# VectorE takes three pieces of batch 1's start-up in another order: the second relu half's low part last

## The edit

On VectorE, `hidden_low(0, 1)` moves from ahead of `keys_low(1)` and `weigh_values(1)` to behind them. No instruction is added or taken out, and no other engine's list is touched.

```diff
             dve.tensor_scalar(gates[:, 1:2], gates[:, 2:3], 0.5, None, ALU.mult).then_inc(dve_const, 1)
-            hidden_low(0, 1)
             keys_low(1)
             weigh_values(1)
+            hidden_low(0, 1)
             dve.wait_ge(dve_const, 4)
```

## What the kernel has to compute

```python
emb  = layernorm(x) + ctx
k, v = emb @ wk + bk, emb @ wv + bv
ek   = exp(k - max(k, axis=time))
den  = ew @ ek                   # ew = exp of the banded bias, less its row maximum
num  = ew @ (ek * v)
attn = (sigmoid(emb @ wq + bq) * num / den) @ wo + bo
a    = layernorm(attn + emb)
ff   = relu(a @ w1 + b1) @ w2 + b2
x1   = x + tanh(g_xattn) * layernorm(ff + a)
# then x1 + tanh(g_ffn) * sigmoid(xr @ W_r) * (relu(xk @ W_k)**2 @ W_v)
```

## The kernel as it stood

| | before |
|---|---|
| median of 3 runs | 486.41 us (486.39 to 486.46) |
| the profiled execution's own time | 485.78 us |
| its span | 484.1 us |
| TensorE matmul busy | 456.2 us, 94% |
| VectorE busy | 391.7 us, 81% |
| ScalarE busy | 239.2 us, 49% |
| GpSimd busy | 257.2 us, 53% |

### One profiled run, no edit

How to read it: one execution, slowest core, us unless ns; L and a number is a source line. 1 busy time by engine, 2 the same in 40 slices (tenths; PEclk the granted TensorE clock), 3 DMA queues, 4 the chain that set the end, 5 groups by cost and what they waited for, 6 DMA issues and landing times.

```text
span 484.1 us, 8157 instructions
## 1 busy us (share of the span) xinstructions
PE 456.2 (94%) x3068; PEld 413.4 (85%) x3068; DVE 391.7 (81%) x725; ACT 239.2 (49%) x367; POOL 257.2 (53%) x234
## 2 busy tenths in 40 slices
PE   7889989899999999999999999999999998989775
PEld 7779779789889998989889998989889987979765
DVE  4998859987959987798959987798949974795967
ACT  3582662655374544755374544755363535356323
POOL 2574843663497356853497356853494257551520
PEclk9999999999999999999999999999999999999969
DMA  8730310101002200112002200110001100020002
GB/s 261 262 130 26 129 45 2 43 28 62 0 1 88 87 2 1 43 55 78 0 1 89 87 3 1 43 60 29 0 2 43 45 2 0 25 64 1 2 0 87
DMA packets 21894, 23.35 MB, mean 48 GB/s; under 512 B 992, under 2 KB 20960, under 8 KB 21856
## 3 DMA queue, kind: packets, MB, share of 16 engines
q1 hardware_dynamic: 20768, 21.26, 13.5%
q10 hardware_dynamic: 1088, 1.57, 1.0%
HBM read 18.64 MB, written 4.19 MB: 47 GB/s over the span
## 4 chain that ended last, share of the span: by engine, by line
PE 50%; issue 15%; DVE 14%; POOL 14%; ACT 4%; DMA 2%; ACTq 0%; POOLq 0%; DVEq 0%
PE ps L1160 46%; DVE y L626 5%; POOL hid_lo L224 3%; POOL xk_lo L224 2%; PE ps L1166 2%; DVE xk L694 2%; POOL a_rows L411 1%; DMA hid<-in_wo 1%; PE ps L1175 1%; DVE y L623 1%; POOL x_beta L411 1%; DVE hid_lo L775 1%; POOL emb L411 1%; ACT xk_hi L991 1%; DMA x_in<-in_x 1%
## 5 line engine op out<-in xcount | busy, mean ns | idle before, releaser
L1160 PE MATMUL ps<-w_hi,hid_hi 128*128 128x256 f32 x320 | 80.0, 289 | 3.0 <-DVE y L633 1.7
L1160 PE MATMUL ps<-w_lo,hid_hi 128*128 128x256 f32 x320 | 78.3, 280 | 0.0
L775 DVE SCALAR_TENSOR_TENSOR hid_lo<-ps,neg_b,hid 128x512 fp32r<-128x512 f32 x64 | 44.0, 738 | 42.1 <-ACT hid L1036 42.1
L1160 PEld LDWEIGHTS ps<-w_hi,hid_hi 128*128 128x128 f32 x320 | 60.1, 188 | 6.4 <-DVE y L633 4.2
L1160 PEld LDWEIGHTS ps<-w_lo,hid_hi 128*128 128x128 f32 x320 | 60.5, 189 | 0.2
L626 DVE RECIPROCAL y<-y 128x512 f32<-128x512 f32 x16 | 53.6, 3353 | 0.5
L1030 ACT ACTIVATE hid_hi<-ps,b 128x512 fp32r<-128x512 f32 x64 | 40.4, 685 | 25.9 <-PE ps L1160 25.9
L1160 PE MATMUL ps<-a_hi,w_hi 128*128 128x512 f32 x128 | 50.8, 397 | 0.8 <-ACT a_hi L1019 0.8
L1160 PE MATMUL ps<-a_hi,w_lo 128*128 128x512 f32 x128 | 50.8, 396 | 0.0
L1160 PE MATMUL ps<-w_hi,hid_lo 128*128 128x256 f32 x320 | 45.7, 285 | 3.5 <-DVE hid_lo L775 2.3
L224 POOL TENSOR_TENSOR ev_lo<-res,ev_hi 128x1024 fp32r<-128x1024 f32 x8 | 19.1, 2385 | 51.2 <-ACT ev_hi L979 51.2
(11 more groups left out here) (218 smaller groups left out, 1287.5 us busy)
## 6 DMA issues: line engine op xcount, KB each, us to landing
x_in<-in_x SPq DMA_DIRECT2D x8, 512.0 KB, 4.2
emb<-in_ctx SPq DMA_DIRECT2D x8, 512.0 KB, 3.5
x_beta<-in_x SPq DMA_DIRECT2D x8, 512.0 KB, 3.6
out<-out_sb SPq DMA_DIRECT2D x7, 512.0 KB, 2.9
hid<-in_w SPq DMA_DIRECT2D x2, 512.0 KB, 7.0
x<-in_pos ACTq DMA_DIRECT2D x1, 512.0 KB, 5.0
out_sb<-in_pos ACTq DMA_DIRECT2D x1, 512.0 KB, 6.7
x<-in_w SPq DMA_DIRECT2D x1, 512.0 KB, 3.9
```

Of the source, the lines that this page charges most:

```text
L775: dve.scalar_tensor_tensor(out=tile(hid_lo[q % 2], b, T), in0=bank(HP[q], b), scalar=neg_b1[:, m:m + 1], in1=tile(hid[q % 2], b, T), op0=A ...
L1160: return pe.matmul(o, s, m, start=start, stop=stop, skip_group_check=True)
```

## Timing with the edit

Run time stayed within half a per cent, down by 0.39%.

The changed kernel takes 484.71 us (median of 22 readings, 483.52 to 486.28), and the kernel before, read beside it, 486.44 us (22 readings, 484.72 to 488.35). The ratio is 0.9961, 95% interval 0.9948 to 0.9974. That is 1.9 us less, with an interval of 1.3 to 2.5 us (the ratio isn't that of the two medians, which are 1.73 us apart).

What follows compares the result with a forecast made beforehand. The prediction took TensorE's wait for VectorE's keys' low part as the bound where the change acts. Of 2.34 us idle about 1.15 is won, so 486.41 - 1.15 = 485.26, called 485.3 us, range 484.8 to 486.2.

Steps and rivals of the forecast that it cites:

- VectorE's new order: VectorE: keys' low part from about 63.2 to 64.4, weighting to 65.5, relu low parts 65.4 to 66.8, half a microsecond later.
- The wait that comes back: TensorE before the transposes of the keys' sums: of 2.34 us idle about 1.15 us won, the rest waits for the relu.
- The shift reaches the end whole: After the transposes: ScalarE's copy, VectorE's next subtraction and all behind them come 1.15 us sooner, to the end.
- The strongest way to slower, one more slice at a low clock: TensorE's clock: one more 12.1 us slice at 0.6 speed loses about 4 us, giving about 489.3 us; slower by over 0.2%: 0.05.
- 486.41 - 1.15 = 485.3, with 484.8 as the lower end: Whole kernel: time before less the won 1.15 us gives 485.3 us, range 484.8 to 486.2; faster by over 0.2%: 0.64.

Runs made afterwards that it cites:

- the change, second trace: The changed kernel timed once more with no edit, against the kernel before: median 483.84 us in 12 readings, ratio 0.9964.

## Review

### Why the prediction was right about the path and wrong about the size

The main cause of the measured gain, for 1.16 us of its 1.9, is that VectorE makes the keys' low part as soon as their high part exists, in time in which it used to wait for ScalarE's shifted relu, so that TensorE, which waited 2.34 us for that low part, now waits 1.25 us for the relu's low part instead. Moving the keys' low part alone, with the weighting left behind, brought the transposes of the keys' sums 1.67 us forward and the lowest reading down to 483.22 us from 484.73; moving the weighting alone left the wait at 2.35 us and the lowest reading at 484.74; and a further VectorE instruction of 1.14 us behind the weighting (the filler) put the changed kernel's lowest reading back to 484.85. Eight traces, cut into three stretches that begin where `ek_hi` (the keys' high part) starts, show it, in us:

| kernel | `ek_hi` starts | from there to the transposes | from them to the last reciprocal | from it to the end of the span |
|---|---|---|---|---|
| before | 62.13 | 5.93 | 329.4 | 86.6 |
| before, second trace | 61.11 | 5.93 | 329.4 | 86.6 |
| before, TensorE kept busy in its wait | 62.24 | 5.94 | 329.3 | 86.6 |
| only the weighting ahead | 61.19 | 5.94 | 329.4 | 86.6 |
| the change with the filler | 61.18 | 5.89 | 330.2 | 86.7 |
| the change | 62.90 | 4.77 | 329.3 | 86.7 |
| the change, second trace | 61.24 | 4.76 | 329.4 | 86.6 |
| only the keys' low part ahead | 61.27 | 4.26 | 329.5 | 86.6 |

Point by point:

- **VectorE's new order.** The prediction had the keys' low part begin 1.07 us after `ek_hi` begins and the relu's low parts 3.27 us after it. Measured: 63.94 - 62.90 = 1.04 us and 66.21 - 62.90 = 3.31 us. Right.
- **The wait that comes back.** It foresaw that TensorE would run on through the low products and then stop for the relu, at the wait ahead of the transposes, and that of 2.34 us about 1.15 us would be won. The trace shows a remaining wait of 1.25 us and the transposes 1.16 us sooner. Right.
- **The shift reaches the end whole.** The prediction moved ScalarE's copy of the sums and VectorE's next subtraction forward by the same 1.15 us and then everything behind them. Counted from `ek_hi`, the subtraction came 68.97 - 62.13 = 6.84 us after it before and 68.59 - 62.90 = 5.69 us now. The last two columns are the same for before and after within 0.1 us, 329.4 and 86.6 us: nothing downstream gives time back, and nothing adds any. The lowest readings differ by 484.72 - 483.52 = 1.20 us in the first comparison and by 484.73 - 483.68 = 1.05 us in the second. Right.
- **The strongest way to slower, one more slice at a low clock.** The prediction priced one more slice of 12.1 us at 0.6 of full speed at about 4 us (12.1 x 0.4 is 4.8). No trace shows such a slice beyond the one that the page of the kernel before already has. The clock did fall for 3 to 4 us between 24.5 and 28 us in the changed kernel's first trace, and that cost 0.77 us. Such a fall belongs to an execution: the second trace of the same kernel has none there, and it lies ahead of every reordered instruction, so it was no effect of the change.
- **486.41 - 1.15 = 485.3, with 484.8 as the lower end. This step failed.** The forecast was the median of three readings of the kernel before less the part of the wait that is won. That term of 1.15 us was measured as 1.9 us (1.3 to 2.5), although the restart of TensorE that it stands for did come 1.16 us sooner. The sum treated the time of before, three readings within 0.07 us, as one number that the shift is taken from. It is the middle of a spread: 22 readings of the same kernel run from 484.72 to 488.35 us. The measured difference is that of two such spreads, and the range left only 0.5 us below the forecast for it. By the lowest readings an undisturbed execution gained 1.05 to 1.2 us; the other 0.7 us is that the changed kernel's readings lay nearer to their own lowest value.

One part of the spread can be read from two traces of the kernel before alone, where `ek_hi` starts 1.02 us apart. ScalarE, VectorE and GpSimd in the start-up of the slower of the two, in the order of the timelines:

```profile
12.84 1.06 ACT L945 ACTIVATE w_hi<-hid 128x1024 fp32r<-128x1024 f32 x1 [0.24 <-DMA hid<-in_wo]
...
13.93 2.07 DVE L609 TENSOR_TENSOR w_lo<-hid,w_hi 128x1024 fp32r<-128x1024 f32 x1 [0.35 <-ACT w_hi L945]
15.92 1.21 DVE L564 TENSOR_REDUCE pos_nmax<-x 128x2 f32<-128x1024 f32 x1
...
13.87 1.05 POOL L461 TENSOR_SCALAR_AFFINE_SELECT out_sb<-out_sb 128x1024 f32<-128x1024 f32 x1
```

And of the quicker:

```profile
12.46 1.05 ACT L945 ACTIVATE w_hi<-hid 128x1024 fp32r<-128x1024 f32 x1
...
13.54 1.42 DVE L609 TENSOR_TENSOR w_lo<-hid,w_hi 128x1024 fp32r<-128x1024 f32 x1
14.88 1.21 DVE L564 TENSOR_REDUCE pos_nmax<-x 128x2 f32<-128x1024 f32 x1
...
13.84 2.03 POOL L461 TENSOR_SCALAR_AFFINE_SELECT out_sb<-out_sb 128x1024 f32<-128x1024 f32 x1
```

In the slower execution a weight landed so late that ScalarE waited for it. VectorE's subtraction of that weight began 0.39 us later, and it then took 2.07 us instead of 1.42. In the quicker one it was rather GpSimd's mask beside it that was stretched, to 2.03 us from 1.05. Together this moved the start of VectorE's next reduction by 1.04 us, and with it what follows. The Trainium skill ("SBUF — State Buffer", section "Who interferes with whom") says that a VectorE instruction with two SBUF inputs and a GpSimd instruction that reads SBUF exclude each other, and that the order of issue decides which of them is held up. The trace agrees: in the slower execution GpSimd's mask started first (13.87 against 13.93) and VectorE was stretched, in the quicker one VectorE started first (13.54 against 13.84) and GpSimd was. Added to this come falls of the clock, of 0.8 us each in the two traces that show one in the start-up or just behind it, that of the changed kernel and that with the filler. What the slowest readings of the kernel before are made of, up to 3.7 us above its lowest, no trace shows.

Whether the change makes such disturbances rarer, or the draws only fell so, stays open. The mean reading less the lowest one of the same kernel was 1.8, 1.6, 1.9 and 1.4 us in the four sets of the kernel before, and 1.1 and 0.7 us in the two sets of the changed one. Of 86 readings of the kernel before 32 lie over 2.3 us above the lowest of their set, and of 34 of the changed kernel only 2, which speaks for a real difference. But it doesn't go with the shorter wait: with the filler (idle 2.40 us) the mean less the lowest was 0.7 us, with TensorE kept busy in the wait (idle 0.76 us) 1.3 us, with the weighting alone ahead (idle 2.35 us) 1.1 us, and with the keys' low part alone ahead (idle 0.77 us) 0.1 us, and of the 34 readings of the three kernels among these that start the transposes no sooner than before, only 3 lie so high.

Nor does the difference need a change at all: these three kernels and the kernel before, timed against itself, came out at 0.9985 to 0.9989, each with 1 inside its interval (two and two of them share their readings of the kernel before). Measured from there and not from 1, the changed kernel's 0.9961 and 0.9964 are 1.0 to 1.4 us less, which is the earlier restart. So the other 0.7 us is most likely a matter of how the baseline's readings fell; it isn't shown.

### What to carry to other kernels

When an engine idles for an input and the next instruction on its list already has its own, look at what waits for that next one: here the swap was worth the difference between the old wait's end and the next wait's end, 1.16 us of 2.34, and the second wait (here for the relu's low part) has to be looked up in the waiting engine's program before the sum is written. To keep the shift, place only what the waiting engine needs ahead; the weighting that was moved along kept TensorE's restart 0.5 us later than it could be. And when a sum is worth less than half a per cent, compare traces from a common event just ahead of the change, take the baseline from many readings, and give the range the width of the readings' own spread, since here 1 us of start-up came and went between two executions of one kernel, and 0.8 us for a fall of the clock between two of another.

### What the runs showed of the hardware

TensorE's clock fell to its lower level for 3 to 4 us at 24.5 us in one execution and at 68.1 us in another, 1.9 us after a TensorE wait of 1.38 us had ended and 1.0 us after one of 2.40 us. In other executions a wait of 1.38 us and waits of 2.33 to 2.35 us at the same places were followed by a granted clock of 1.00. The cost was 0.77 and 0.8 us. The Trainium skill ("TensorE: Matmul & The Clock Gate", section "What's actually happening") describes two levels, 1.2 and 2.4 GHz, and a clock that is set by how busy TensorE has been of late; the granted 0.50 at 25 to 27 us is the lower of the two. Near the end of the span the clock was low in every trace. Between 450 and 472 us its mean was 0.77 in the kernel before and 0.84 in the changed one, some 3 us less at the low level, and yet the last stretch took 86.6 or 86.7 us in all eight.
